# Routed rows of a mixture-of-experts kernel in units of 14 and 7 rows instead of 16 and 8

## What was changed

The large unit has 14 rows (448 columns) and the small one 7 rows (224 columns). To hold any distribution of the 256 pairs over 8 experts, 18 large units and 7 small ones are laid out: 301 slots in place of 312. The shared units keep their 512 columns. The operations on activations of routed units run over the unit's own width. Loops and unit numbers follow from the new counts, and the routing code counts in steps of 14 and 7 up to the 128 rows that an expert can have, which is 20 comparisons for each expert in place of 16.

```diff
-FULL = K * B // T
 HALF = E - 1
+RT, RH = 14, 7
+FULL = ((K * B + E * (RH - 1)) // RH - HALF) // 2
+STEPS = -(-B // RT)
 UNITS = HALF + FULL
-SLOTS = T * FULL + T // 2 * HALF
+END = RT * FULL + RH * HALF
+SLOTS = END + END % 2
+W = RT * S
...
-        xg = [sb(f"xg{i}", [P, 2, N], f32r) for i in range(2)]
-        xg_half = sb("xg_half", [P, 2, N // 2], f32r)
+        xg = [sb(f"xg{i}", [P, 2, W], f32r) for i in range(2)]
+        xg_half = sb("xg_half", [P, 2, W // 2], f32r)
...
         def rows(kind):
-            return T // 2 if kind == "h" else T
+            if kind == "s":
+                return T
+            return RH if kind == "h" else RT
+
+        def width(kind):
+            return N if kind == "s" else W
...
-            with pe.Fori(LATE, LATE + 7, 2) as v:
+            with pe.Fori(LATE, SH - 2, 2) as v:
...
-                act.activation(a_hi[a][:], U[q % 2][:] if early else g[a][:], ACT.Copy).then_inc(ahi_done, 1)
+                act.activation(a_hi[a][:, 0:w], U[q % 2][:] if early else g[a][:, 0:w], ACT.Copy).then_inc(ahi_done, 1)
...
-                    act.activation(g[(ring + j) % NB][:], G[j % 2][:], ACT.Gelu_apprx_tanh
+                    w = width(this)
+                    act.activation(g[(ring + j) % NB][:, 0:w], G[j % 2][:, 0:w], ACT.Gelu_apprx_tanh
...
-                dve.tensor_tensor(a_lo[a][:], U[q % 2][:] if early else g[a][:], a_hi[a][:].bitcast(f32), ALU.subtract
+                dve.tensor_tensor(a_lo[a][:, 0:w], U[q % 2][:] if early else g[a][:, 0:w],
+                                  a_hi[a][:, 0:w].bitcast(f32), ALU.subtract
...
-                    dve.tensor_tensor(U[j % 2][:] if early else g[a][:], g[a][:], U[j % 2][:], ALU.mult
+                    w = width(this)
+                    dve.tensor_tensor(U[j % 2][:] if early else g[a][:, 0:w], g[a][:, 0:w], U[j % 2][:, 0:w], ALU.mult
```

More of the change, by code:

```diff
@@ L46 @@
 TILES = B // T
-FULL = K * B // T
 HALF = E - 1
+RT, RH = 14, 7
+FULL = ((K * B + E * (RH - 1)) // RH - HALF) // 2
+STEPS = -(-B // RT)
 UNITS = HALF + FULL
-SLOTS = T * FULL + T // 2 * HALF
+END = RT * FULL + RH * HALF
+SLOTS = END + END % 2
+W = RT * S
 NB = I // P
 FIRST = 3
+SH = FIRST + UNITS
 ALL = TILES + UNITS
@@ L64 @@
 C_TRI, C_ONE, C_STEP, C_TRI8, C_B, C_TILE, C_OWN, C_IOTA, C_ID, C_END = np.cumsum(
-    [0, P, P, B // (T // 2), E * E, 1, UNITS, UNITS, SLOTS, P]).tolist()
+    [0, P, P, 2 * STEPS, E * E, 1, UNITS, UNITS, SLOTS, P]).tolist()
 C_EARLY = C_IOTA + E
@@ L76, in constants @@
     c[:, C_IOTA:C_ID] = np.arange(SLOTS)
-    steps = T * np.arange(B // T)
-    c[:, C_STEP:C_TRI8] = np.concatenate([steps, steps + T // 2])
+    steps = RT * np.arange(STEPS)
+    c[:, C_STEP:C_TRI8] = np.concatenate([steps, steps + RH])
     e = np.arange(E)
@@ L156, in moe_lora_kernel @@
         ident = sb("ident", [P, P], f32r)
-        more = sb("more", [P, E, B // (T // 2)])
+        more = sb("more", [P, E, 2 * STEPS])
         counts = sb("counts", [P, E])
@@ L263, in first_slot @@
             if kind == "h":
-                return (v - FIRST) * (T // 4) + FULL * T
+                return half(v - FIRST) * RH + FULL * RT
             if kind == "m":
-                return (v - FIRST - 1) * (T // 2)
-            return (v - LATE + HALF) * T
+                return (v - FIRST - 1) * RH
+            return (v - LATE + HALF) * RT
         def half(r):
@@ L317, in _ @@
             fetch(LATE + 1, 1, "m")
-            with sp.Fori(LATE + 2, LATE + 7, 2) as v:
+            with sp.Fori(LATE + 2, SH - 2, 2) as v:
                 fetch(v, 0, "f")
                 fetch(v + 1, 1, "f")
-            fetch(LATE + 8, 0, "f")
+            fetch(SH - 1, 0, "f")
             for t in range(TILES):
@@ L482, in _ @@
             unit(LATE - 1, 1, "m", "h", 2, buf=0)
-            with pe.Fori(LATE, LATE + 7, 2) as v:
+            with pe.Fori(LATE, SH - 2, 2) as v:
                 unit(v, 0, "f", "f", 2, buf=1)
                 unit(v + 1, 1, "f", "f", 2, buf=0)
-            unit(LATE + 8, 0, "f", "f", 2, buf=1)
-            unit(26, 1, "s", "f", 2, t=3)
+            unit(SH - 1, 0, "f", "f", 2, buf=1)
+            unit(SH, 1, "s", "f", 2, t=3)
             pe.wait_ge(lora_split, 1)
[L490 to L493, removed]
+            unit(SH + 1, 0, "s", "s", 2, t=4, after_step=[(2, lora_in_products, (0,)), (3, lora_out_product, (0,))])
+            for v in (SH + 2, SH + 3):
+                t = 2 * (v - SH) - 3
+                unit(v, (v - SH + 1) % 2, "s", "s", 2, t=v - SH + FIRST, after_step=[
                     (0, lora_in_products, (t,)), (1, lora_out_product, (t,)),
                     (2, lora_in_products, (t + 1,)), (3, lora_out_product, (t + 1,))])
-            unit(30, 1, "s", "s", 2, t=7, after_step=[(0, lora_in_products, (5,)), (1, lora_out_product, (5,))])
-            down(30, 1, "s", 2, 2, (sh_hi, sh_lo))
-            down(30, 1, "s", 2, 3, (sh_hi, sh_lo))
+            unit(SH + 4, 1, "s", "s", 2, t=7, after_step=[(0, lora_in_products, (5,)), (1, lora_out_product, (5,))])
+            down(SH + 4, 1, "s", 2, 2, (sh_hi, sh_lo))
+            down(SH + 4, 1, "s", 2, 3, (sh_hi, sh_lo))
             lora_in_products(6)
@@ L541, in split_weights, with high_part, unit @@
                 act.activation(w_hi[par][:, c], w_raw[par][:, c], ACT.Copy).then_inc(whi_done, 1)
-            def high_part(q, a):
+            def high_part(q, a, w=N):
                 early = isinstance(q, int) and q < NB * FIRST
                 act.wait_ge(mul_done, q + 1)
-                act.activation(a_hi[a][:], U[q % 2][:] if early else g[a][:], ACT.Copy).then_inc(ahi_done, 1)
-            def unit(v, par, this="s", ring=2, nxt=False, between=(), caught_up=None):
+                act.activation(a_hi[a][:, 0:w], U[q % 2][:] if early else g[a][:, 0:w], ACT.Copy).then_inc(ahi_done, 1)
+            def unit(v, par, this="s", ring=2, nxt=False, between=(), caught_up=None, before="f"):
                 early = isinstance(v, int) and v < FIRST
@@ L559, in unit @@
                         act.wait_ge(alo_done, q - NB + 1)
-                    act.activation(g[(ring + j) % NB][:], G[j % 2][:], ACT.Gelu_apprx_tanh
+                    w = width(this)
+                    act.activation(g[(ring + j) % NB][:, 0:w], G[j % 2][:, 0:w], ACT.Gelu_apprx_tanh
                                    ).then_inc(gelu_done, 1)
                     if not (early or j == caught_up):
-                        high_part(q - 1, (ring + j - 1) % NB)
+                        high_part(q - 1, (ring + j - 1) % NB, w if j else width(before))
                     for k, on, chunk in splits(this) if nxt else ():
@@ L614, in _ @@
             unit(LATE - 1, 1, "m", nxt=True)
-            with act.Fori(LATE, LATE + 7, 2) as v:
+            with act.Fori(LATE, SH - 2, 2) as v:
                 unit(v, 0, "f", nxt=True)
                 unit(v + 1, 1, "f", nxt=True)
-            unit(LATE + 8, 0, "f")
+            unit(SH - 1, 0, "f")
             def split_lora():
@@ L622, in split_lora @@
                 act.activation(lora_hi[:], lora_raw[:], ACT.Copy).then_inc(lora_hi_done, 1)
-            unit(26, 1, between=[(0, split_lora, ())])
+            unit(SH, 1, between=[(0, split_lora, ())])
             act.wait_ge(bias_in, 16)
[L626 to L629, removed]
+            unit(SH + 1, 0, before="s", between=[(1, split_z, (0,)), (2, split_h, (0,)), (3, split_z, (1,)), (3, output, (0, OB))])
+            for v in (SH + 2, SH + 3):
+                t = 2 * (v - SH) - 3
+                unit(v, (v - SH + 1) % 2, before="s", between=[(0, split_h, (t,)), (1, split_z, (t + 1,)), (1, output, (t, OB)),
                                               (2, split_h, (t + 1,)), (3, split_z, (t + 2,)), (3, output, (t + 1, OB))])
-            unit(30, 1, between=[(0, split_h, (5,)), (1, output, (5, OB)), (2, split_z, (6,))])
-            high_part(first_step(30, "s") + NB - 1, 1)
+            unit(SH + 4, 1, before="s", between=[(0, split_h, (5,)), (1, output, (5, OB)), (2, split_z, (6,))])
+            high_part(first_step(SH + 4, "s") + NB - 1, 1)
             split_h(6)
@@ L710, in count_units @@
                 seen(step(dve.tensor_tensor(
[L711 to L714, removed]
+                    more[:], length.unsqueeze(2).to_broadcast([P, E, 2 * STEPS]),
+                    const_sb[:, C_STEP:C_TRI8].unsqueeze(1).to_broadcast([P, E, 2 * STEPS]), ALU.is_gt)))
+                step(dve.reduce_sum(ceil_count, more[:, :, 0:STEPS], AX.X))
+                seen(step(dve.reduce_sum(counts[:], more[:, :, STEPS:], AX.X)))
                 left = step(dve.tensor_tensor(odd[:], ceil_count, counts[:], ALU.subtract))
-                step(dve.scalar_tensor_tensor(rest[:], counts[:], -float(T), rank, ALU.mult, ALU.add))
-                step(dve.scalar_tensor_tensor(past_rest, counts[:], -float(T), rank, ALU.mult, ALU.add))
+                step(dve.scalar_tensor_tensor(rest[:], counts[:], -float(RT), rank, ALU.mult, ALU.add))
```

(44 more changed lines are left out.)

## The computation

```python
def _gemma_mlp(x, gate_w, up_w, down_w):
    g = jnp.einsum('bsh,hi->bsi', x, gate_w)
    u = jnp.einsum('bsh,hi->bsi', x, up_w)
    return jnp.einsum('bsi,ih->bsh', jax.nn.gelu(g, approximate=True) * u, down_w)

rw = softmax(router_logits); w, sel = top_k(rw, 2); w = w / w.sum(-1, keepdims=True)
out = sum over experts e of dense_w[:, e] * _gemma_mlp(x, gate_e, up_e, down_e)
out = out + _gemma_mlp(x, shared_gate, shared_up, shared_down)
x = x + out
# then: x + x @ W_base.T + b_base + 2 * sum_e cond[:, e] * (x @ As_e.T @ Bs_e.T)
```

## Where the time went without the edit

| what | before |
|---|---|
| median of 3 runs | 261.83 us |
| the profiled execution | 261.97 us, span 260.2 us |
| TensorE matmul busy | 253.0 us (97%) |
| TensorE weight load busy | 209.5 us (81%) |
| VectorE busy | 228.8 us (88%) |
| ScalarE busy | 182.1 us (70%) |
| GpSimd busy | 154.5 us (59%) |
| chain of waits, by engine | TensorE 89%, VectorE 4%, ScalarE 3%, DMA 2%, issue 1% |
| granted TensorE clock | full speed in all 40 slices |

### Its profile

One profiled execution on the slowest core, in us unless ns is written; L12 is line 12 of the kernel. 1 busy time (PEld: TensorE's weight loads), 2 busy tenths in 40 slices (PEclk: granted clock), 3 DMA queues, 4 the chain that ended last, 5 costly groups with the idle time before them and its releaser, 6 DMA issues.

```text
span 260.2 us, 5204 instructions
## 1 busy us (share of the span) xinstructions
PE 253.0 (97%) x1217; PEld 209.5 (81%) x1217; DVE 228.8 (88%) x394; ACT 182.1 (70%) x331; POOL 154.5 (59%) x468
## 2 busy tenths in 40 slices
PE   7899999999999999999999999999999999999985
PEld 6678898989898888888888888888888878888861
DVE  4987979898989898999999999999977898998882
ACT  5966768777777777777776778767755556666533
POOL 0886961859595949481666445664200999999000
PEclk9999999999999999999999999999999999999999
DMA  6835033333333333333333311330000001111102
GB/s 205 304 104 178 6 122 121 123 121 122 121 121 121 121 121 121 121 125 123 121 122 121 119 49 74 121 121 1 0 3 0 1 0 44 40 42 41 58 25 81
DMA packets 7042, 23.96 MB, mean 92 GB/s; under 512 B 1136, under 2 KB 1648, under 8 KB 7024
## 3 DMA queue, kind: packets, MB, share of 16 engines
q1 hardware_dynamic: 6880, 23.50, 26.3%
q10 hardware_dynamic: 144, 0.26, 0.4%
HBM read 21.66 MB, written 2.10 MB: 91 GB/s over the span
## 4 chain that ended last, share of the span: by engine, by line
PE 89%; DVE 4%; ACT 3%; DMA 2%; issue 1%; SPq 0%; DVEq 0%
PE D L333 9%; PE U L333 9%; PE U L334 9%; PE D L334 9%; PE U L335 9%; PE D L335 9%; PE G L333 9%; PE G L334 9%; PE G L335 9%; DMA w_raw<-shared_w 2%; PE OB L333 1%; PE OB L335 1%; PE OB L334 1%; DVE a_lo L787 1%; DVE g L799 1%
## 5 line engine op out<-in xcount | busy, mean ns | idle before, releaser
L560 ACT ACTIVATE g<-G 128x512 f32<-128x512 f32 x110 | 65.9, 599 | 46.8 <-PE G L335 31.3
L988 POOL CAST xg<-x_hl 128x64 fp32r x256 | 70.7, 330 | 33.0 <-issue 33.0
L799 DVE TENSOR_TENSOR g<-g,U 128x512 f32<-128x512 f32 x98 | 67.2, 685 | 17.2 <-PE U L335 11.6
L787 DVE TENSOR_TENSOR a_lo<-g,a_hi 128x512 fp32r<-128x512 f32 x98 | 69.8, 713 | 0.1
L547 ACT ACTIVATE a_hi<-g 128x512 fp32r<-128x512 f32 x98 | 61.1, 623 | 0.7 <-DVE g L799 0.7
L1038 POOL TENSOR_TENSOR w_raw<-y 128x32 f32 x128 | 39.1, 346 | 17.0 <-DVE y L813 17.0
L781 DVE TENSOR_TENSOR w_lo<-w_raw,w_hi 128x512 fp32r<-128x512 f32 x62 | 43.9, 708 | 0.0
L541 ACT ACTIVATE w_hi<-w_raw 128x512 fp32r<-128x512 f32 x69 | 43.0, 623 | 0.0
L333 PE MATMUL D<-a_hi,w_hi 128*128 128x512 f32 (+1 forms) x92 | 33.4, 363 | 0.0
L334 PE MATMUL D<-a_lo,w_hi 128*128 128x512 f32 (+1 forms) x92 | 32.9, 358 | 0.0
L335 PE MATMUL D<-a_hi,w_lo 128*128 128x512 f32 (+1 forms) x92 | 32.8, 357 | 0.0
(11 more groups left out here) (169 smaller groups left out, 490.8 us busy)
## 6 DMA issues: line engine op xcount, KB each, us to landing
w_raw<-skill_w SPq DMA_DIRECT2D x23, 768.0 KB, 4.3
acc<-xT SPq DMA_DIRECT2D x8, 256.0 KB, 5.9
out_dram<-w_raw SPq DMA_DIRECT2D x8, 256.0 KB, 2.0
w_raw<-shared_w SPq DMA_DIRECT2D x2, 256.0 KB, 5.1
w_raw<-shared_w ACTq DMA_DIRECT2D x1, 256.0 KB, 2.8
cond_er<-condT SPq DMA_DIRECT2D x16, 4.0 KB
const_sb<-const SPq DMA_DIRECT2D x1, 216.0 KB, 6.1
const_sb<-const SPq DMA_DIRECT2D x1, 195.5 KB, 4.9
```

What stands on the lines that cost most here:

```text
L560: act.activation(g[(ring + j) % NB][:], G[j % 2][:], ACT.Gelu_apprx_tanh).then_inc(gelu_done, 1)
L787: dve.tensor_tensor(a_lo[a][:], U[q % 2][:] if early else g[a][:], a_hi[a][:].bitcast(f32), ALU.subtract).then_inc(alo_done, 1)
L799: dve.tensor_tensor(U[j % 2][:] if early else g[a][:], g[a][:], U[j % 2][:], ALU.mult).then_inc(mul_done, 1)
L988: last = pool.tensor_copy(x[:, :, i * S:(i + 1) * S], x_hl[:, :, ds(row[i], S)])
```

## Timing with the edit

Run time went up by 0.82%.

The changed kernel takes 263.74 us (median of 5 runs, 263.35 to 264.94) against 261.83 us before. The ratio is 1.0082, with a 95% interval of 1.0066 to 1.0098: it is 0.8% slower. The forecast was 259.5 us.

A forecast was written before the change was run, and what follows sets the result against it. The prediction took TensorE, through the routed units, to bound the kernel. From 261.8 us it took 2.9 us off for large and small units together and added 0.6 us of waits: 259.5 us, range 257.8 to 262.0 us.

The forecast's parts named there:

- Gathers shrink with the rows: Gathers for routed units: claimed to shrink with the rows per unit; no time was given for them in the sum.
- That TensorE bounds the routed units: Routed units: TensorE busy for all 92.40 us of the large-unit stretch, VectorE for 85.71 us, so TensorE's pitch sets the sum.
- The pitch of large units: Large units' matmuls: 0.226 us at 512 columns, 0.199 us at 448; 130.2 us before, 129.1 us after, 1.1 us less.
- The pitch of small units: Small units' matmuls at 224 columns: 0.112 us, set by a weight-load floor, instead of 0.119 us; 1.8 us less.
- The rival in which few columns run at half the rate: Small units: 0.192 us a matmul at 224 columns, 18 us more, 280 us; slower by over 0.3% had 0.24.
- New waits for VectorE: Large units: VectorE at 6.9 us against TensorE's 7.2 us, with two more sets of weight splits; 0.6 us of waits added.

## Looking back

### Why the prediction was wrong

The main cause of the slowdown is one that the forecast did not have. The change moved the lists of row numbers in the table from every 16th to every 14th word. GpSimd's load of a list into its registers went from 1.05 us to 3.17 us for each second large unit, and this load stands between the release of a buffer and the gather into it. The gathers then ended only as their units were due, and TensorE lost about 0.45 us at each of four late units. With the lists put back on multiples of 16 and 8 words, and the units and widths left as they were, the kernel took 260.52 us instead of 263.74 us: 3.2 us of the miss of 4.2 us against the forecast of 259.5 us. The same kernel is then faster than the one before, 261.83 us, as was forecast. The other way round, the kernel before took 265.81 us when its lists were moved by two words.

Point by point:

- The step that failed was "Gathers shrink with the rows", by which the gathers got no term in the sum. It took the gather for its copies, and even these stayed at 3.9 to 4.4 us where they had been 4.3 us, as a copy beside one of VectorE's subtractions for the low parts takes 0.7 us in place of 0.24 us, and a late gather of 14 rows meets four of them where one of 16 rows had met three. The load ahead of them was not looked at; it counts as issue time and appears in no list of busy groups. The trace of before already held its 1.05 us, though nothing in it could show what another place of the list costs.
- That TensorE bounds the routed units was right for the kernel with aligned lists: there it is busy for all of the 160.79 us of the routed stretch. In the change itself it was busy for 162.98 of 163.82 us, and the waits for the gathers came on top.
- The pitch of large units, the distance between the starts of neighbouring matmuls, was mis-sized. The forecast drew a straight line through the pitches at 256 and 512 columns, which gave 0.199 us for 448; it measured 0.203 us. Over 18 x 36 matmuls that turns a forecast gain of 1.1 us into a loss of about 1 us: the large units went from 132.3 us (16) to 133.3 us (18) with aligned lists. Why 448 columns cost more than the line says stays open. With aligned lists single distances of 0.199, 0.203 and 0.207 us follow each other within a unit; with the narrower columns alone, in the kernel before, almost all are 0.207 us, as they are in two of the late units of the change itself.
- The pitch of small units was right. The same line gave 0.106 us for 224 columns, but the forecast took the 0.11 us between weight loads as a floor and said 0.112 us; the trace has 0.111 us. The seven units gained 2.3 us with aligned lists, where 1.8 us was forecast. The rival in which few columns run at half the rate did not come: it asked for 0.192 us. In the Trainium skill, the page "TensorE: Matmul & The Clock Gate", section "LDWEIGHTS (loading the stationary operand)", a weight load takes its columns divided by 1.2 in ns, 107 ns for 128. The weight loads 0.11 us apart around the 128-column matmuls of the kernel before agree, and so does the pitch of 0.111 us at 224 columns.
- New waits for VectorE, forecast at 0.6 us, did not come. With aligned lists, between 113 and 193 us, VectorE is busy for 76.92 of 80.00 us, 96%, and TensorE for all 80.00 us; no two of its matmuls start more than 0.21 us apart. Here a second engine at 96% cost nothing.

The sum again with what was measured: 261.8 us, less 2.3 us for the small units, plus 1.0 us for the large ones, gives 260.5 us, the time with aligned lists. Another 2.8 us of lost time in large units and 0.2 us in small ones give 263.5 us, near the 263.74 us of the change.

### What to carry to other kernels

When a tile size changes, every index that is computed from it moves too. Ask of each small table at what address a reader now begins, most of all where the size was a power of two. Follow the chain from a buffer's release to its refill with all that lies between, control instructions included, and compare its length with the unit's: a tighter period turns room into a wait. What does not depend on a release belongs ahead of the wait for it, and ahead of other waits too. Here it was enough to begin every list at a multiple of 16 or 8 words, 3.2 us for 42 more words of table. And where each unit has fixed costs, fewer slots are no gain by themselves: here 4% fewer slots came with 2 more units, and with the late gathers removed 1.3 us of gain is left.

### What the runs showed of the hardware

- GpSimd's load of a list of int32 into registers takes 1.05 us for 16, 1.28 us for 14, 1.02 us for 7 and 0.57 us for 8 when the list begins at a multiple of four words (16 bytes). The very first load of an execution took some 0.2 us longer. Two words off, 16 take 3.60 us, 14 take 3.17 us and 8 take 1.83 us.
- One and three words off cost the same as two. The changed kernel's small lists of 7 begin at words 252, 259, 266 and so on, every one at another place. These are the loads of the third, fourth, fifth and sixth of them, which begin two, one, none and three words past a multiple of four:

```profile
L999 POOLq TENSOR_LOAD <-slot_i x1: 1622/1622/1622, 49.3 to 49.3; - x1
L999 POOLq TENSOR_LOAD <-slot_i x1: 1604/1604/1604, 62.9 to 62.9; - x1
L999 POOLq TENSOR_LOAD <-slot_i x1: 1021/1021/1021, 72.6 to 72.6; - x1
L999 POOLq TENSOR_LOAD <-slot_i x1: 1619/1619/1619, 86.0 to 86.0; - x1
```

- An estimate fitted to the loads of 16 and 8 is 0.06 us a register in groups of four, 0.22 us a register otherwise, and 0.06 to 0.08 us fixed. For an aligned list of 14, three groups and two single ones, it gives 1.25 us against 1.28 us measured, and for 7 it gives 0.99 us against 1.02 us. It is a fit; that the load works in groups of four is not shown otherwise.
- In the Trainium skill, "Runtime: NRT & Kernel Launch", section "Instruction fetch mechanics", a register load has about 200 ns a register "even for bulk"; its section "The ~15µs preamble/postamble breakdown" describes such loads as coming from HBM, while the lists here lie in the core's own memory, SBUF. The 200 ns agree with the shifted lists (3.60 us for 16), and not with the aligned ones, where 1.05 us for 16 is a third of it; here the measurement decides.
- One of GpSimd's copies of 128 x 64 numbers takes 0.23 to 0.24 us, and some 0.7 us when VectorE subtracts with all operands in SBUF beside it. From 110 us to the end of the gathers, in all six traces, each copy of over 0.4 us runs beside such a subtraction for 0.35 us or more, and no copy of under 0.3 us for more than 0.25 us. Sixteen copies take 4.32 us with three long ones and 5.19 us with five.
